# Transposing the normalised rows by DMA instead of on TensorE in a three-layer graph network

## The diff under test

The normalised rows are split in row layout: ScalarE writes `n_hi` and VectorE `n_lo`, both from `nrm` in SBUF. SyncE's queue then issues two DMA transposes per unit, 128x1024 of 16 bits each, into `nt_hi` and `nt_lo`, whose layout becomes block, feature half, row. TensorE's eight transposes and their use of `xb` go. `hidden` waits for both DMAs, `skip_scale` waits for the low half, and each split waits for the transpose that last read its buffer.

```diff
--- before.py
+++ after.py
@@ -116,8 +116,10 @@
         x_hi = sb("x_hi", [P, T, D], BF16)
         x_lo = sb("x_lo", [P, T, D], BF16)
         nrm = [sb(f"nrm{i}", [P, T, D], F32) for i in range(NN)]
-        nt_hi = [sb(f"nt_hi{i}", [P, KD, TOK], F16) for i in range(2)]
-        nt_lo = [sb(f"nt_lo{i}", [P, KD, TOK], F16) for i in range(2)]
+        n_hi = sb("n_hi", [P, T * D], F16)
+        n_lo = sb("n_lo", [P, T * D], F16)
+        nt_hi = [sb(f"nt_hi{i}", [P, T, KD, P], F16) for i in range(2)]
+        nt_lo = [sb(f"nt_lo{i}", [P, T, KD, P], F16) for i in range(2)]
         g_hi = [sb(f"g_hi{i}", [P, TOK], BF16) for i in range(3)]
         g_lo = [sb(f"g_lo{i}", [P, TOK], BF16) for i in range(3)]
 
@@ -144,7 +146,6 @@
         f2_bank = psum("f2_bank", [P, T, D], F32)
         xb_pt = xb[:].rearrange("p (g c i) -> p g c i", g=G, c=R)
         xb_agg = xb[:].rearrange("p (t d) -> p t d", t=T)
-        xb_nt = xb[:].rearrange("p (k n) -> p k n", k=KD)
 
 
         s_x = [sem(f"s_x{i}") for i in range(XS)]
@@ -189,7 +190,8 @@
         s_rs = [sem(f"s_rs{i}") for i in range(3)]
         s_nmr = [sem(f"s_nmr{i}") for i in range(3)]
         s_n1 = sem("s_n1")
-        s_nt = sem("s_nt")
+        s_nhi = sem("s_nhi")
+        s_nlo = sem("s_nlo")
         s_nthi = sem("s_nthi")
         s_ntlo = sem("s_ntlo")
         s_f1 = sem("s_f1")
@@ -250,6 +252,16 @@
                 sp.wait_ge(s_mstore[w % 2], 16 * (PL // 2))
                 sp.wait_ge(s_smax, w - 1)
                 sp.dma_start(mask_bytes(w), stored_mask(w)).then_inc(s_mask[w % 2], 16)
+
+            def transpose_n(w):
+                if w >= 2:
+                    sp.wait_ge(s_f1, FC * (w - 1))
+                sp.wait_ge(s_nhi, w + 1)
+                sp.dma_start(nt_hi[w % 2][:].rearrange("p t k n -> p (t k) n"), n_hi[:], transpose=True)\
+                  .then_inc(s_nthi, 16)
+                sp.wait_ge(s_nlo, w + 1)
+                sp.dma_start(nt_lo[w % 2][:].rearrange("p t k n -> p (t k) n"), n_lo[:], transpose=True)\
+                  .then_inc(s_ntlo, 16)
 
             def load_x0(v):
                 if v - LAST0 >= 2:
@@ -299,6 +311,7 @@
             load_adj(4)
             for l in range(1, L):
                 load_w2(l)
+            transpose_n(0)
             load_adj(5)
 
             def step(u):
@@ -310,6 +323,8 @@
                     load_adj(u + 6)
                 if layer(u + 5) is not None and layer(u + 5) > 0:
                     load_mask(u + 5)
+                if u + 1 < U:
+                    transpose_n(u + 1)
                 if layer(u - 2) == L - 1:
                     store_out(u - 2)
 
@@ -333,7 +348,7 @@
             def p_transposes(w):
                 pe.wait_ge(s_exp, T * (w + 1))
                 if w > 0:
-                    pe.wait_ge(s_ntlo, w)
+                    pe.wait_ge(s_y, T * w)
                 for t in range(T):
                     for c in range(R):
                         mm = pe.transpose(xb_pt[:, t // R, c, (t % R) * P:(t % R + 1) * P],
@@ -351,23 +366,17 @@
                                        start=(i == 0), stop=(i == len(parts) - 1))
                 mm.then_inc(s_agg, 1)
 
-            def n_transposes(w):
-                pe.wait_ge(s_n1, w + 1)
-                for k in range(KD):
-                    for t in range(T):
-                        mm = pe.transpose(xb_nt[:, k, t * P:(t + 1) * P],
-                                          nrm[w % NN][:, t, k * P:(k + 1) * P], ident[:])
-                mm.then_inc(s_nt, 1)
-
             def hidden(u, c):
                 l, q = layer(u), FC * u + c
                 if c == 0:
-                    pe.wait_ge(s_ntlo, u + 1)
+                    pe.wait_ge(s_nthi, 16 * (u + 1))
+                    pe.wait_ge(s_ntlo, 16 * (u + 1))
                 if q >= NB1:
                     pe.wait_ge(s_glo, q - NB1 + 1)
                 parts = [(a, b, k) for k in range(KD) for a, b in ((w1_hi, nt_hi), (w1_hi, nt_lo), (w1_lo, nt_hi))]
                 for i, (a, b, k) in enumerate(parts):
-                    mm = pe.matmul(f1_bank[q % NB1][:], a[:, l, k, c * P:(c + 1) * P], b[u % 2][:, k, :],
+                    mm = pe.matmul(f1_bank[q % NB1][:].rearrange("p (t n) -> p t n", t=T),
+                                   a[:, l, k, c * P:(c + 1) * P], b[u % 2][:, :, k, :],
                                    start=(i == 0), stop=(i == len(parts) - 1))
                 mm.then_inc(s_f1, 1)
 
@@ -401,7 +410,6 @@
                 aggregate(0, g)
             shift_through_w1(0, range(FC // 2, FC))
             shift_through_w1(1)
-            n_transposes(0)
             scores(2)
             p_transposes(1)
             shift_through_w1(2)
@@ -413,7 +421,7 @@
             pe.wait_ge(s_w2lo, 1)
             pe.wait_ge(s_whi, 2)
 
-            def iteration(u, prev, mid, agg_, front):
+            def iteration(u, prev, agg_, front):
                 hidden(u, 0)
                 if prev:
                     project(u - 1, 5)
@@ -423,8 +431,6 @@
                 hidden(u, 2)
                 if prev:
                     project(u - 1, 7)
-                if mid:
-                    n_transposes(u + 1)
                 hidden(u, 3)
                 project(u, 0)
                 hidden(u, 4)
@@ -449,7 +455,7 @@
                     pe.wait_ge(s_w1lo, KD * L)
                     pe.wait_ge(s_w2lo, L)
                     pe.wait_ge(s_whi, 2 * L)
-                iteration(u, u > 0, u + 1 < U, u + 2 < U, u + 4 < U)
+                iteration(u, u > 0, u + 2 < U, u + 4 < U)
             for c in range(5, FC):
                 project(U - 1, c)
 
@@ -496,9 +502,10 @@
                 a.then_inc(s_n1, 1)
 
             def n_high(w):
-                act.wait_ge(s_nt, w + 1)
-                act.activation(nt_hi[w % 2][:].rearrange("p k n -> p (k n)"), xb[:], ACT.Identity)\
-                   .then_inc(s_nthi, 1)
+                act.wait_ge(s_n1, w + 1)
+                if w > 0:
+                    act.wait_ge(s_nthi, 16 * w)
+                act.activation(n_hi[:], nrm[w % NN][:].rearrange("p t d -> p (t d)"), ACT.Identity).then_inc(s_nhi, 1)
 
             def gelu(u, c):
                 l, q = layer(u), FC * u + c
@@ -708,9 +715,11 @@
                 v.then_inc(s_mv[i], 1)
 
             def n_low(w):
-                dve.wait_ge(s_nthi, w + 1)
-                dve.tensor_tensor(nt_lo[w % 2][:].rearrange("p k n -> p (k n)"), xb[:],
-                                  nt_hi[w % 2][:].rearrange("p k n -> p (k n)"), ALU.subtract).then_inc(s_ntlo, 1)
+                dve.wait_ge(s_nhi, w + 1)
+                if w > 0:
+                    dve.wait_ge(s_ntlo, 16 * w)
+                dve.tensor_tensor(n_lo[:], nrm[w % NN][:].rearrange("p t d -> p (t d)"), n_hi[:], ALU.subtract)\
+                   .then_inc(s_nlo, 1)
 
             def gl(u, c):
                 q = FC * u + c
@@ -874,7 +883,7 @@
 
             def skip_scale(u):
                 b = nrm[u % NN][:]
-                pool.wait_ge(s_nt, u + 1)
+                pool.wait_ge(s_nlo, u + 1)
                 pool.tensor_tensor(b, b, across(g1_row, layer(u)), ALU.mult).then_inc(s_hb1, 1)
 
             def skip_shift(u):
```

## The program it belongs to

```python
for l in range(3):
    scores = leaky(si[:, :, None] + sj[:, None, :] + attn_b[l])      # masked by the adjacency
    agg = jnp.einsum('bij,bjd->bid', softmax(scores), x)
    h = layernorm(x + agg, g1[l], beta1[l])                          # x: (32, 256, 256)
    ff = gelu(h @ W1[l] + b1[l]) @ W2[l] + b2[l]                     # 256 -> 1024 -> 256
    x = layernorm(h + ff, g2[l], beta2[l])
out = _layernorm(x0 + x)
```

## Where the time went without the edit

| | before |
|---|---|
| time, median of 3 (lowest to highest) | 1315.04 us (1313.51 to 1316.34) |
| time of the profiled execution; its span | 1315.15 us; 1313.1 us |
| TensorE (PE) busy | 1261.8 us, 96% |
| ScalarE (ACT) busy | 1034.8 us, 79% |
| VectorE (DVE) busy | 1016.7 us, 77% |
| GpSimd (POOL) busy | 769.2 us, 59% |
| DMA moved | 56.85 MB, mean 43 GB/s |

### Profiler output for the unedited kernel

How to read it: one execution, slowest core, us unless ns; L and a number is a source line. 1 busy time by engine, 2 the same in 40 slices (tenths; PEclk the granted TensorE clock), 3 DMA queues, 4 the chain that set the end, 5 groups by cost and what they waited for, 6 DMA issues and landing times.

```text
span 1313.1 us, 25784 instructions
## 1 busy us (share of the span) xinstructions
PE 1261.8 (96%) x9120; PEld 919.0 (70%) x9120; DVE 1016.7 (77%) x3322; ACT 1034.8 (79%) x1847; POOL 769.2 (59%) x621
## 2 busy tenths in 40 slices
PE   4779999999999999999999999999999999999994
PEld 4657777777777777777777777777777777777763
DVE  7569988888877777777777777777787888887655
ACT  4288888887878787888878788887889888988763
POOL 2336674655465456546545654665677677767753
PEclk9599999999999999999999999999999999999997
DMA  9612111111000000000000000001012111211112
GB/s 285 216 41 73 50 41 60 62 41 41 17 17 9 17 9 9 9 17 9 9 17 10 9 9 17 9 9 39 19 41 72 51 41 52 63 41 34 55 43 64
DMA packets 50576, 56.85 MB, mean 43 GB/s; under 512 B 6800, under 2 KB 42640, under 8 KB 50448
## 3 DMA queue, kind: packets, MB, share of 16 engines
q1 hardware_dynamic: 48144, 51.01, 12.4%
q10 hardware_dynamic: 2304, 4.20, 0.9%
HBM read 42.62 MB, written 12.58 MB: 42 GB/s over the span
## 4 chain that ended last, share of the span: by engine, by line
PE 94%; ACT 2%; DVE 2%; POOL 1%; DMA 0%; issue 0%; ACTq 0%; SPq 0%; POOLq 0%; DVEq 0%
PE f_bank L381 38%; PE f_bank L370 37%; PE xb L350 10%; PE xb L339 3%; PE xb L358 3%; PE s_bank L329 2%; PE f_bank L390 1%; DMA attn_b_row<-in_L_gnn_attn_b 0%; ACT e L473 0%; DVE bs L699 0%; POOL w_lo L902 0%; DVE junk L623 0%; ACT nrm L494 0%; POOL rs L867 0%; DVE mask L640 0%
## 5 line engine op out<-in xcount | busy, mean ns | idle before, releaser
L381 PE MATMUL f_bank<-w_hi,g_hi 128*128 128x256 bf16 x1536 | 419.0, 273 | 0.1
L381 PE MATMUL f_bank<-w_lo,g_hi 128*128 128x256 bf16 x1536 | 419.0, 273 | 0.0
L381 PE MATMUL f_bank<-w_hi,g_lo 128*128 128x256 bf16 x1536 | 418.9, 273 | 0.0
L506 ACT ACTIVATE f_bank<-f_bank,b_col 128x512 f32<-128x512 f32 x384 | 252.3, 657 | 82.3 <-PE f_bank L370 81.1
L514 ACT ACTIVATE g_hi<-f_bank 128x512 bf16<-128x512 f32 x384 | 227.5, 593 | 111.9 <-PE f_bank L381 109.3
L718 DVE TENSOR_TENSOR g_lo<-f_bank,g_hi 128x512 bf16<-128x512 f32 x384 | 260.1, 678 | 45.9 <-ACT g_hi L514 45.6
L370 PE MATMUL f_bank<-nt_hi,w_hi 128*128 128x512 f16 x768 | 292.0, 380 | 0.0
L370 PE MATMUL f_bank<-nt_lo,w_hi 128*128 128x512 f16 x768 | 291.9, 380 | 0.0
L370 PE MATMUL f_bank<-nt_hi,w_lo 128*128 128x512 f16 x768 | 291.8, 380 | 0.0
L878 POOL TENSOR_TENSOR nrm<-nrm,g_row 128x1024 f32<-128x1024 f32 x48 | 113.4, 2362 | 261.2 <-PE xb L358 261.2
L381 PEld LDWEIGHTS f_bank<-w_hi,g_hi 128*128 128x128 bf16 x1536 | 150.4, 98 | 48.4 <-issue 0.9
(11 more groups left out here) (68 smaller groups left out, 2186.5 us busy)
## 6 DMA issues: line engine op xcount, KB each, us to landing
x_store<-in_x SPq DMA_DIRECT2D x16, 512.0 KB, 4.9
stage<-in_adj SPq DMA_DIRECT2D x16, 512.0 KB, 4.0
mask<-mask_store SPq DMA_DIRECT2D x32, 256.0 KB, 2.7
stage<-in_x SPq DMA_DIRECT2D x16, 512.0 KB, 3.8
out<-stage SPq DMA_DIRECT2D x16, 512.0 KB, 2.9
x_store<-in_L_gnn_W SPq DMA_DIRECT2D x6, 1024.0 KB, 12.2
mask_store<-mask ACTq DMA_DIRECT2D x16, 256.0 KB, 3.6
g_row<-in_L_gnn_g SPq DMA_DIRECT2D x2, 384.0 KB, 12.4
```

What stands on the lines that cost most here:

```text
L381: mm = pe.matmul(f2_bank[:, t, :], a[q % 3][:, t * P:(t + 1) * P], b[:, l, c, :], start=(c == 0 and i == 0 and t % 2 == 0), stop=(c == FC ...
L506: act.activation(f1_bank[q % NB1][:], f1_bank[q % NB1][:], ACT.Gelu, bias=b1_col[:, l, c:c + 1])\
```

## On the chip

New time over old: 0.984, so faster.

| | before | after |
|---|---|---|
| time, median (lowest to highest) | 1315.28 us (1313.51 to 1316.34) | 1294.47 us (1293.56 to 1295.27) |
| ratio after / before, 95% interval | | 0.984 (0.982 to 0.985) |
| profiled execution; its span | 1315.15 us; 1313.1 us | 1294.78 us; 1293.0 us |
| TensorE busy | 1261.8 us | 1229.6 us |
| VectorE busy | 1016.7 us | 1109.4 us |

The kernel is 20.8 us faster, half of the 41.4 us that the eight transposes held TensorE's queue. VectorE, whose work is the same, shows 92.7 us more.

What follows compares the result with a forecast made beforehand. TensorE was taken to bound the kernel's middle, busy all 400.00 us between 400 and 800 us. The sum was 1315.0 - 41.4 (transposes) + 1.5 (stalls) = 1275 us, with a range of 1270 to 1400 us.

Steps and rivals of the forecast that it cites:

- the DMA transposes stay off the path: Per unit, both DMA transposes have 14.9 us, 7.4 us each in sequence, before the next unit's first hidden matmul; nothing waits.
- The feared case of 10 us: Each DMA transpose takes 10 us, the pair 5.1 us too long in 47 units: about 1515 us; slower given 0.31.
- 47 times 0.88 is 41.4 us: Eight transposes leaving TensorE's queue save 0.88 us in each of 47 units, unit 0 excepted: 41.4 us.
- until another wait ends last: Whatever leaves TensorE's queue shortens each unit, up to the point where a different wait ends last; no size given.
- 1 to 2 us for all stalls that follow: Whole-kernel allowance for stalls after GpSimd's later skip-row scaling and VectorE's normalising some 2 us later; 1.5 us in the sum.
- GpSimd would start about 2 us later: Skip-row scaling waits for the low half, ready near 643.5 instead of 641.35 us; VectorE normalises the previous unit some 2 us later.
- The start of the kernel, taken as unchanged: Unit 0's transposes lie in the prologue, off the steady path, so no saving was counted there.
- with little between: Whole-kernel time would be either close to 1275 us or clearly above the old time, hardly anything in between.

## Afterwards

### Why the prediction was right in its direction, and mis-sized in two terms

**The main cause.** A unit is one of 48 passes of the same loop; in the steady part it took 25.64 us before and takes 25.04 us after. The change gives back these 0.60 us in each of units 5 to 45 (24.5 us up to the start of unit 47), and loses 4.3 us in units 1 to 4. It does so because TensorE limited the kernel (busy for all 400 us between 400 and 800 us) and had eight transposes less to issue. That the transposes are what counts is shown by the kernel that left them out and put nothing in their place: 1287.7 us, against 1294.5 us for the change and 1315.3 us before.

**Right: the DMA transposes stay off the path.** The prediction gave the pair 14.9 us, 7.4 us each, before the next unit would wait. Each landed in 3.2 us (median). In one steady unit the second of the pair was issued at 587.35 us, and the next unit's first matmul with `W1` came at 601.39 us, so some 10.8 us were left behind the landing; and steady units took the same 25.04 us with the TensorE transposes left out and no DMA transpose. The feared case of 10 us, drawn from a load of 3 KB in four-byte pieces that took 9.0 us, didn't come; that load was no guide to the transposing DMA here. The nearest row was the plain load of the same 256 KB, at 2.7 us.

**Wrong: "47 times 0.88 is 41.4 us" comes back whole.** Only 0.60 us per unit did. The share of TensorE's queue was right, but another wait stood behind it: the prediction said that a unit shortens "until another wait ends last", and put that wait at nothing. The product with `W2` (the projection) has one PSUM bank, and VectorE's addition has to empty it before the next unit's first projection. Before, that addition and the matmuls behind it stood so:

```profile
640.43 1.22 DVE L724 TENSOR_TENSOR x_store<-f_bank,nrm 128x1024 f32<-128x1024 f32 x1 [2.18 <-PE f_bank L381]
...
642.19 0.38 PE L370 MATMUL f_bank<-nt_hi,w_lo 128*128 128x512 f16 x1
...
642.40 0.27 PE L381 MATMUL f_bank<-w_hi,g_hi 128*128 128x256 bf16 x1
```

The addition ended at 641.65 us; the first projection started at 642.40 us, behind the transposes and one eighth of the product with `W1`. From the end of the addition to the projection's start the changed kernel shows 0.15 us (585.59 to 585.74), so before the bank was free for the projection at about 641.80 us, 0.60 us ahead. Taking 0.88 us out of the queue uses up those 0.60 us and leaves 0.28 us of waiting. It could have been read from the trace of the kernel before. Two runs show it: with the transposes left out and no DMA transpose at all, steady units took the same 25.04 us; with TensorE's transposes of the attention weights moved into the gap, they took 24.77 us, 0.87 us below the kernel before, and the kernel 1283.2 us. Over units 5 to 46 this term is 42 x 0.88 = 37.0 us expected, 24.5 us measured.

**Wrong in size: 1 to 2 us for all stalls that follow.** The prediction saw that GpSimd would start about 2 us later and pass that on to VectorE. It allowed too little for the first layer. Units 1 to 4 should have been 3.5 us shorter (4 x 0.88) and became 4.3 us longer, 7.9 us lost. The uncovered wait of 0.28 us above is little of it: with the attention transposes moved into it, these four units took 106.72 us instead of 106.92 us. In the first layer VectorE also builds masks and splits weights, and GpSimd splits a weight matrix twice, just ahead of the row statistics that ScalarE needs. Before, these splits started in units 1 and 3 (117.60 and 168.89 us); after, they slid into units 2 and 4 (120.42 and 174.50 us). The timeline of the changed kernel shows the second:

```profile
174.50 4.07 POOL L911 TENSOR_TENSOR w_lo<-x_store,w_hi 128x2048 bf16<-128x2048 f32 x1
...
181.13 0.39 POOL L879 TENSOR_TENSOR nmr<-nm,rs 128x4 f32<-128x4 f32 x1
```
```profile
181.55 0.60 ACT L500 ACTIVATE nrm<-nrm,nmr,rs 128x256 f32<-128x256 f32 x1 [3.81 <-POOL nmr L879]
```

ScalarE waits 3.81 us for the statistics; in the same unit before, the wait was 0.27 us:

```profile
175.88 1.58 ACT L494 ACTIVATE nrm<-nrm,nmr,rs 128x256 f32<-128x256 f32 x3 [0.27 <-POOL nmr L870]
```

The chain of work that ended last between 94 and 201 us, which holds units 1 to 4, was TensorE's alone before; after, at least 50% of it is GpSimd's operations, one behind the other in its queue (shares by line, before and then after, where the list goes on with smaller ones):

```profile
by line: PE f_bank L370 41.1%; PE f_bank L381 41.0%; PE xb L350 9.8%; PE xb L339 3.3%; PE xb L358 3.3%; PE s_bank L329 1.6%
```
```profile
by line: POOL nrm L892 9.4%; POOL nrm L887 8.8%; POOL x_lo L907 7.8%; POOL w_lo L911 7.5%; issue 7.2%; POOL rs L876 6.4%; POOL x_store L898 6.0%; PE f_bank L378 5.2%; PE f_bank L390 4.9%; DVE n_lo L721 4.5%; POOL x_store L896 4.4%; DVE g_lo
```

That the later start of GpSimd's scaling causes this is shown: with the transposes left out, units 2 to 4 took 25.2 us each; as soon as that scaling waited for the low half, still without any DMA transpose, they took 27.9, 26.3 and 27.8 us. Moving GpSimd's shift away from VectorE's dot products, and so behind its scaling of the new features, won back 3.7 us of it.

**The sum.** Gains up to the start of unit 47 are 40.5 us expected (46 x 0.88) and 20.3 us measured. 12.5 us of the difference lies in units 5 to 46 (about 11.5 us of it the uncovered wait, 41 x 0.28, the rest unit 46, which took 21.78 us against 21.71 us before) and 7.9 us in the four units of the first layer. The start of the kernel, taken as unchanged, came out 0.1 us earlier only because unit 0 started 5.8 us earlier and took 5.7 us longer; that was luck. The prediction also held that the time would be close to 1275 us or above the old time, "with little between"; 1294.5 us lies halfway between. The predicted range held it because it had been left open upwards for slow DMA transposes, and they were not what filled it: that too was luck.

### What to carry to other kernels

When work is taken out of a saturated engine's queue, look at the next instructions behind it: for each wait of theirs, measure how long the thing they wait for had been ready. The smallest of these slacks (here 0.60 us) caps what the removal (0.88 us) can give, and moving other work into the freed place can win back the rest. A wait that is moved later on an engine off the path can put that engine on the path where it has most to do, here in three units out of 48, so look at the heaviest units and not at the average one.

### What the runs showed of the hardware

A VectorE dot product with both inputs in SBUF that started inside a GpSimd addition on SBUF data was held until that ended, in 43 of 43 cases: 2.56 us where it takes 0.41 to 0.42 us alone, and a mean of 678 ns over all 384 where it was 424 ns. VectorE's busy time grew by 93 us in the changed kernel without any more work, and moving the GpSimd addition took 83 us off again (the dot products alone 93 us), so "busy" includes being held. SBUF — State Buffer of the Trainium skill, section Who interferes with whom, says that a VectorE instruction with two SBUF inputs contends with a GpSimd instruction that reads SBUF, and that the ports that they share are an exclusive lock. By that rule, the trace agrees: all 43 ended within 0.3 us after the addition. In the steady part of this kernel it cost no time at all: unit times were 25.04 us with the collision and without it.

Two SBUF-to-SBUF DMA transposes per unit, of 256 KB in 16-bit elements, issued from one queue, took 3.2 us each from issue to landing (median of 48; the longest of the high half, in which the loads of the kernel's start also run, took 10.8 us). They take much of the DMA engines' time. SyncE's queue before and then after (packets, MB, share of the time of 16 engines):

```profile
q1 hardware_dynamic: 48144, 51.01, 12.4%
```
```profile
q1 hardware_dynamic: 149520, 76.19, 25.2%
```

The 96 transposes add half as many bytes as the queue moved before (25.2 MB), but about as much engine time as all of those took.
